# A dilated 7x7 convolution by evaluation points: rows in 3 tiles of 8 outputs from 14 points instead of 4 tiles of 6 from 12

**Profiler page.** The page is one execution under the profiler, slowest core; times in us unless marked ns, Lnnn a source line. Parts: engine busy times, 40 slices in busy tenths (PEclk is TensorE's granted clock), DMA queues, the critical chain, the costliest instruction groups (busy, mean ns, idle before and its releaser), DMA issues. The chain is left out here.

```text
span 999.0 us, 18982 instructions
## 1 busy us (share of the span) xinstructions
PE 927.6 (93%) x7395; PEld 708.7 (71%) x7395; DVE 732.0 (73%) x1817; ACT 543.3 (54%) x985; POOL 147.5 (15%) x165
## 2 busy tenths in 40 slices
PE   2887999999999999979999947999999999999997
PEld 2776666777677667646999934777777777777776
DVE  4797466368647844977579857778978897888877
ACT  4795334435344512223456438576867777686751
POOL 1110000000000010100213221111211121122112
PEclk9998999999999999989999868999999999999999
DMA  9813111004101105454458446354255335424211
GB/s 219 215 48 95 49 48 48 25 5 129 53 25 53 39 24 157 144 161 89 115 151 231 126 127 143 95 126 95 62 152 106 64 80 159 97 53 92 64 33 48
DMA packets 135112, 96.02 MB, mean 96 GB/s; under 512 B 63611, under 2 KB 129548, under 8 KB 134924
## 3 DMA queue, kind: packets, MB, share of 16 engines
q1 hardware_dynamic: 135022, 94.81, 37.1%
HBM read 55.95 MB, written 29.40 MB: 85 GB/s over the span
## 5 line engine op out<-in xcount | busy, mean ns | idle before, releaser
L1273 PE MATMUL pM<-V,U 128*128 128x368 f16 (+3 forms) x2016 | 323.4, 316 | 0.0
L1273 PEld LDWEIGHTS pM<-V,U 128*128 128x128 f16 x2016 | 195.7, 98 | 103.2 <-issue 2.3
L1963 DVE SCALAR_TENSOR_TENSOR gl<-gf,sc,gh 128x384 f16<-128x384 f32 x192 | 147.9, 807 | 51.6 <-ACT gh L1776 51.5
L1785 ACT ACTIVATE gf<-pH,b1c,sc 128x384 f32<-128x384 f32 x192 | 127.8, 669 | 89.2 <-issue 73.4
L2094 PE MATMUL pH<-xT,w1h 128*128 128x384 f16 x768 | 158.2, 329 | 6.9 <-DMA xT<-xs 4.5
L2110 PE MATMUL pY<-w2h,gl 128*128 128x256 f16 x576 | 157.0, 273 | 0.0
L2110 PE MATMUL pY<-w2l,gh 128*128 128x256 f16 x576 | 157.0, 273 | 0.0
L2110 PE MATMUL pY<-w2h,gh 128*128 128x256 f16 x576 | 157.0, 273 | 0.0
L745 ACT CAST V<-pV 128x384 f16<-128x384 f32 x96 | 45.7, 478 | 156.3 <-PE pV L1244 156.3
L901 DVE TENSOR_TENSOR V<-pV,V 128x384 f16<-128x384 f32 x96 | 52.0, 552 | 88.6 <-ACT V L745 88.3
L1776 ACT ACTIVATE gh<-gf,sc 128x384 f16<-128x384 f32 x192 | 115.4, 616 | 0.0
(11 more groups left out here) (259 smaller groups left out, 1335.7 us busy)
## 6 DMA issues: line engine op xcount, KB each, us to landing
xa<-in_xt SPq DMA_DIRECT2D x16, 576.0 KB, 6.6
xs_scratch<-xs SPq DMA_DIRECT2D x16, 576.0 KB, 3.9
tk<-t_scratch SPq DMA_DIRECT2D x24, 384.0 KB, 3.9
out<-o SPq DMA_DIRECT2D x23, 384.0 KB, 2.9
xs<-in_ew SPq DMA_DIRECT2D x16, 512.0 KB, 4.2
U<-xs_scratch SPq DMA_DIRECT2D x16, 480.0 KB, 4.8
w1r<-in_ew SPq DMA_DIRECT2D x8, 512.0 KB, 4.3
w2r<-in_ew SPq DMA_DIRECT2D x8, 512.0 KB, 5.3
```

The lines of the kernel that those rows point to most:

```text
L1273: return nc.tensor.matmul(out[:, :, first:end], U[:, k, hi_u, piece, :], V[:, b % 2, hi_v, k, c, :, first + TILES * d:end + TILES * d], st ...
L1785: nc.scalar.activation(gf[:, (JB * m + j) % GBUFS, :], pH[:, (JB * m + j) % HBUFS, 0:CN], ACT.Gelu, bias=b1c[:, j // FB, j % FB:j % FB + 1 ...
L1963: stt(gl[:, sl, j, :], gf[:, (JB * m + j) % GBUFS, :], scale_of(G_UP), gh[:, sl, j, :], ALU.mult, ALU.subtract).then_inc(g_step, 1)
```

**Old kernel.**

| what | value |
|---|---|
| timed executions | median 1001.24 us, 999.81 to 1005.07 us (3) |
| span of the profiled execution | 999.0 us |
| mean granted TensorE clock | 0.973 |
| TensorE (PE) busy | 927.6 us, 93% |
| VectorE (DVE) busy | 732.0 us, 73% |
| ScalarE (ACT) busy | 543.3 us, 54% |
| convolution products (L1273) | 2016, 323.4 us busy |
| data turns (L1244) | 576 products, 63.8 us busy |

**Computes.**

```python
# x: (4, 256, 48, 48) f32
x = x + conv_attention(ln_c(x))        # ln_c: layer norm over the channels
#   k = conv(x, w1, 7x7, dilation 2, padding 6)      256 -> 128 channels
#   k = relu(k + b1); k = conv(k, w2, 1x1) + b2      128 -> 49
#   k = softmax(relu(batch_norm(k)), over the 49)
#   out = sum over the 49 taps p of shift(x, p) * k[:, p]
t = to_tokens(x)                       # (4, 2304, 256)
t = t + moe(ln_t(t))                   # router on the mean, top 2 of 8 experts
                                       # 256 -> 512 -> gelu -> 256, then layer norm
```

**Change tried.** A tile has 8 outputs, a row 3 tiles, and there are 14 points. A product's full width goes from 4 x 24 x 4 = 384 to 4 x 24 x 3 = 288 columns, and the products per batch from 504 to 588. Each pair of points after the first now updates 8 output slices of 288 elements instead of 6 of 384. The 24 turns of the next batch are spread over the 28 half-slots. The filters take 14 points, so the last two of eight filter groups are read into the homes of the first two once those are turned. Buffers are placed anew.

```diff
-MO = 6
+MO = 8
 TILES = SIDE // MO
-POINTS = [p for a in (1.0, 0.625, 1.5, 0.375, 3.0) for p in (a, -a)] + [0.0]
+POINTS = [p for a in (1.0, 0.53125, 1.65625, 0.28125, 3.15625, 1.15625) for p in (a, -a)] + [0.0]
 NP = len(POINTS) + 1
...
 V_TURNS = CC * NT // 2
 OG = 16
-W_IN_V = 5
+W_HOMES = 6
+UC, VC = 2 * OG * NP, 2 * VCOLS
+W_IN_V = 4
...
-SPLIT_SLOT = {2: 1, 5: 2, 8: 3, 11: 4}
-Y_STEPS = 2 + 8 * (PAIRS - 1) + 2
+SPLIT_SLOT = {2: 1, 6: 2, 9: 3, 12: 4}
+Y_EACH = 2 + MO
+Y_STEPS = 2 + Y_EACH * (PAIRS - 1) + 2
...
-EARLY_SLOTS = {(7, 0): 4, (7, 1): 4, (8, 0): 4, (8, 1): 4, (9, 0): 3, (9, 1): 3, (10, 0): 3, (10, 1): 3, (11, 0): 3, (11, 1): 2}
+EARLY_SLOTS = {(9, 0): 4, (9, 1): 4, (10, 0): 4, (10, 1): 4, (11, 0): 3, (11, 1): 3, (12, 0): 3, (12, 1): 3, (13, 0): 3, (13, 1): 2}
...
+    V_ALL, V_SLOTS = V_TURNS * BI, CC * NP
...
-            homes = ((Vf[0], (0, 0)), (Vf[0], (0, 1)), (Vf[0], (-1, 0)), (Uf, (1, 0)), (Uf, (-1, 1)), (Uf, (1, 1)))
+            homes = ((Vf[0], (0, 0)), (Vf[0], (0, 1)), (Uf, (-1, 0)), (Uf, (-1, 1)), (Uf, (1, 0)), (Uf, (1, 1)))
             for k, (flat, part) in enumerate(homes):
-                home = (0, 0, 0, 2, 2, 2)[k] if g == 0 else 3
+                home = (0, 0, 2, 2, 2, 2)[k] if g == 0 else 3
...
-        at = 5 * UP + G_COLS
-        assert ends[2] + BI * MAP <= at and G_COLS <= UP
+        at = ends[2] + BI * MAP
+        A_FREE = -(-at // UP)
...
-        X_HOMES = [at, at + XT, (NP - 3) * UP, (NP - 2) * UP]
+        ACC = 4 * (B - ADDED) * C
+        acc = Uf[0:TB, at + 2 * XT:at + 2 * XT + ACC].bitcast(F32).rearrange("p (b a c) -> p b a c", a=2, c=C)
+        X_HOMES = [at, at + XT, at + 2 * XT + ACC, at + 3 * XT + ACC]
...
-        wst = ([V[:, 1].rearrange("p b k c i n -> p (b k c i n)").bitcast(F32)[
-                   0:OG * KS, g * KS * C:(g + 1) * KS * C] for g in range(W_IN_V)]
-               + [work[0:OG * KS, g * KS * C:(g + 1) * KS * C] for g in range(OGS - W_IN_V)])
-        Gs = work[0:OG * KS, (OGS - W_IN_V) * KS * C:15 * BW].rearrange("p (a n) -> p a n", a=2)
+        w_homes = ([V[:, 1].rearrange("p b k c i n -> p (b k c i n)").bitcast(F32)[
+                       0:OG * KS, g * KS * C:(g + 1) * KS * C] for g in range(W_IN_V)]
+                   + [work[0:OG * KS, g * KS * C:(g + 1) * KS * C] for g in range(W_HOMES - W_IN_V)])
+        wst = [w_homes[g % W_HOMES] for g in range(OGS)]
...
+        def next_turns(b, k, c):
+            if b == B - 1:
+                return range(0)
+            at = CC * k + c
+            return range(V_ALL * (b + 1) + V_ALL * at // V_SLOTS, V_ALL * (b + 1) + V_ALL * (at + 1) // V_SLOTS)
...
-            for g in range(2, OGS):
+            for g in range(2, W_HOMES):
                 load_w(sp, g)
             for i in range(BI):
                 store_xs(i)
                 load_x(i + XBUFS)
+                if i == 0:
+                    sp.wait_ge(u_turned, U_PAIR)
+                    for g in range(W_HOMES, OGS):
+                        load_w(sp, g)
...
 
             for b in range(B):
                 for k in range(NP):
-                    m = V_TURNS * BI * (b + 1) + 2 * k
-                    if b < B - 1:
+                    for m in next_turns(b, k, 0):
                         v_high(m)
                     if b == 0 and k == 1:
                         act.wait_ge(w2_turned, 2)
@@ -850,8 +868,8 @@
                         copy_m(b, k // 2)
                     if LN_SLOT.get(k - 1) is not None and BI * (b + 1) + LN_SLOT[k - 1] < IMGS:
                         normalise_x(BI * (b + 1) + LN_SLOT[k - 1])
...
             for b in range(B):
                 for k in range(NP):
                     for c in range(CC):
-                        if b < B - 1:
-                            turn_v(V_TURNS * BI * (b + 1) + 2 * k + c)
+                        for m in next_turns(b, k, c):
+                            turn_v(m)
                         conv(b, k, c)
                         if b == 1 and k + c == 0:
                             pe.wait_ge(w2_ready, 1)
```

More of the change, by code:

```diff
@@ L250, in mix_phase @@
         xa = xall[0:TT]
-        work = sb("work", [P, 12 * BW + 2 * MAP], F32)
+        work = sb("work", [P, (6 + MO) * BW + 2 * MAP], F32)
         E = sb("E", [TT, BI, NT * TAPS + EPAD - TAPS], F32)
@@ L257, in mix_phase @@
         Td = sb("Td", [TT, 2, VCOLS], F16)
-        Gt = sb("Gt", [OG * KS, NP * OG], F32)
         st = sb("st", [TT, 2, NT, 6], F32)
@@ L263, in mix_phase @@
         sized = sb("sized", [TT, IMGS, NT], F32)
-        sizes = sb("sizes", [TT, IMGS, NT], F32)
+        sizes_all = sb("sizes", [P, IMGS, NT], F32)
+        sizes = sizes_all[0:TT]
+        bsplit = sizes_all[:, :, :].rearrange("p n t -> p (n t)")[:, 0:TAPS]
         order = sb("order", [TT, TT], F32)
@@ L275, in mix_phase @@
         bias_ones = sb("bias_ones", [P, TT], BF16)
-        bsplit = sb("bsplit", [P, TAPS], F32)
         ones = sb("ones", [P, P], F32)
@@ L280, in mix_phase @@
         sg = sb("sg", [P, PAIRS_OG, 4], F32)
-        dg = sb("dg", [OG * KS, 2, OG * KS], F32)
         back_w = sb("back_w", [CMID, 1], F32)
[L284 to L288, removed]
+        ydata = work[:, 0:MO * BW]
+        sd = work[:, MO * BW:(MO + 4) * BW].rearrange("p (a s n) -> p a s n", a=2, s=2)
+        msb = work[:, (MO + 4) * BW:(MO + 6) * BW].rearrange("p (a n) -> p a n", a=2)
+        aTs = work[0:TAPS, (MO + 6) * BW:].bitcast(F16).rearrange("p (i a n) -> p i a n", i=2, a=2)
+        at = (MO + 6) * BW
         ln_rows = work[0:IMGS * NT, at:at + 2 * TT].rearrange("p (w x) -> p w x", w=2)
@@ L319, in mix_phase @@
               Uf[:, ends[2]:ends[2] + BI * MAP].rearrange("p (i x) -> p i x", i=BI)]
-        at = 5 * UP + G_COLS
-        assert ends[2] + BI * MAP <= at and G_COLS <= UP
+        at = ends[2] + BI * MAP
+        A_FREE = -(-at // UP)
+        assert G_COLS <= UP and ends[0] <= UP * NP and ends[3] + (TSB // 2) * 2 * NB * C <= 2 * NP * CC * BI * ROWT
         XT = 2 * NB * C
-        acc = Uf[0:TB, at + 2 * XT:at + 2 * XT + 4 * (B - ADDED) * C].bitcast(F32).rearrange("p (b a c) -> p b a c", a=2, c=C)
-        X_HOMES = [at, at + XT, (NP - 3) * UP, (NP - 2) * UP]
+        ACC = 4 * (B - ADDED) * C
+        acc = Uf[0:TB, at + 2 * XT:at + 2 * XT + ACC].bitcast(F32).rearrange("p (b a c) -> p b a c", a=2, c=C)
+        X_HOMES = [at, at + XT, at + 2 * XT + ACC, at + 3 * XT + ACC]
         X = [Uf[0:TB, h:h + XT].rearrange("p (t a c) -> p a t c", a=2, t=NB) for h in X_HOMES]
         X_rows = [Uf[0:TB, h:h + XT].rearrange("p (t x) -> p t x", t=NB) for h in X_HOMES]
-        G_FREE, A_FREE, X_FREE = 1, 6, [-(-(h + XT) // UP) for h in X_HOMES]
-        assert at + 4 * XT <= (NP - 3) * UP
+        G_FREE, X_FREE = 1, [-(-(h + XT) // UP) for h in X_HOMES]
+        assert at + 4 * XT + ACC <= (NP - 2) * UP - UP + XT, (at, XT, ACC, UP)
         small = [Uf[:, (NP - 3 + s) * UP + XT:(NP - 2 + s) * UP].bitcast(F32) for s in range(2)]
@@ L463, in halves @@
             return (whole, tile[:, 0:NB - 1, :]), (dram[at + (NB - 1) * TB:at + PIX, :], tile[0:TL, NB - 1, :])
-        wst = ([V[:, 1].rearrange("p b k c i n -> p (b k c i n)").bitcast(F32)[
-                   0:OG * KS, g * KS * C:(g + 1) * KS * C] for g in range(W_IN_V)]
-               + [work[0:OG * KS, g * KS * C:(g + 1) * KS * C] for g in range(OGS - W_IN_V)])
-        Gs = work[0:OG * KS, (OGS - W_IN_V) * KS * C:15 * BW].rearrange("p (a n) -> p a n", a=2)
+        w_homes = ([V[:, 1].rearrange("p b k c i n -> p (b k c i n)").bitcast(F32)[
+                       0:OG * KS, g * KS * C:(g + 1) * KS * C] for g in range(W_IN_V)]
+                   + [work[0:OG * KS, g * KS * C:(g + 1) * KS * C] for g in range(W_HOMES - W_IN_V)])
+        wst = [w_homes[g % W_HOMES] for g in range(OGS)]
+        at = (W_HOMES - W_IN_V) * KS * C
+        Gs = work[0:OG * KS, at:at + UC].rearrange("p (a n) -> p a n", a=2)
+        Gt = work[0:OG * KS, at + UC:at + UC + NP * OG]
+        dg = work[0:OG * KS, at + UC + NP * OG:at + UC + NP * OG + 2 * OG * KS].rearrange("p (a n) -> p a n", a=2)
         spots = U[:, :, :, :, CMID - 2 * OG:CMID].bitcast(F32).rearrange("p k a z n -> p (k a z) n")
@@ L477, in u_in @@
             banks = pA if u % 2 else pM[:, 0:2]
-            return banks[:, :, 0:BW].rearrange("p z (k n) -> p z k n", n=2 * OG)
+            return banks[:, :, 0:UC].rearrange("p z (k n) -> p z k n", n=2 * OG)
         def v_place(m):
@@ L488, in v_in @@
         def v_in(m):
-            return pV[:, m % 2, 0:BW].rearrange("p (k x) -> p k x", k=NP)
+            return pV[:, m % 2, 0:VC].rearrange("p (k x) -> p k x", k=NP)
+        def next_turns(b, k, c):
[3 more added lines that the diff above has]
+            return range(V_ALL * (b + 1) + V_ALL * at // V_SLOTS, V_ALL * (b + 1) + V_ALL * (at + 1) // V_SLOTS)
         def y_pair(b, p):
-            return b * Y_STEPS + (2 if p == 0 else 8 * p - 4)
+            return b * Y_STEPS + (2 if p == 0 else Y_EACH * (p - 1) + 4)
         def shifted(b, i):
```

(16 more changed lines are left out.)

**Outcome.** New time over old: 0.9953, so close to no change.

The changed kernel takes 997.6 us (median of 18 runs, 992.18 to 1002.77) against 1001.22 us before (18 runs, 998.93 to 1005.64). The ratio is 0.9953, with a 95% interval of 0.9938 to 0.9969: some 4 us faster, where 28 were forecast. The profiled spans are nearly equal, 998.8 and 999.0 us, so they show well what offset what; the medians differ by 3.6 us. The profiled execution of the changed kernel belongs to its longer ones: executions at a mean granted clock of 0.964 took 992.2 to 994.1 us, those at 0.956 took 1000.2 to 1002.8 us, and the profile shows 0.956.

What follows compares the result with a forecast made beforehand. The prediction took TensorE to bound the convolution: 40 us saved by shorter products, less 4 us in the prologue, 1 or 2 us in each of batches 1 and 2, and 5 us of last-batch stalls, left 28 us: 973 us (964 to 986).

Steps and rivals of the forecast that it cites:

- The gain of 40 us from shorter products: Convolution on TensorE: products of about 114 ns save 10.5 us in each of three batches and 9 us in the fourth.
- The prologue, put at 4 us more: Before the convolution: 28 tap turns and their evictions grow by a sixth; with smaller data turns, 4 us more.
- VectorE's added work, put at some 3 us a batch: Convolution batches: combinations go from 36 to 54 but are shorter, some 3 us more VectorE work per batch.
- VectorE's bursts in batches 1 and 2: VectorE about 80% busy there, in bursts, expected to cost TensorE 1 or 2 us in each batch.
- The last batch, put at 9 us less and 5 us of stalls: Fourth convolution batch: 76.3 becomes 67.2 us, with 5 us of stalls from early VectorE work beside expert loads.
- The strongest way to end slower: VectorE's queue and expert loads pace every batch: 10 us per batch, 6 in the prologue, 1007 us; slower given 0.03.

**Why the prediction was wrong.**

The forecast was 973 us (964 to 986); the kernel took 997.6 us against 1001.2 before. The main cause of the measured outcome: the batches became too short for the work that VectorE and ScalarE do in them in their fixed order, so TensorE waited, and behind the longer waits its clock fell. In the four convolution batches its idle time rose from 9.6 to 29.7 us, so by 20 us. Its busy time fell by 24 us and not by the 40 forecast; by the granted clock (0.96, 0.96, 0.96 and 0.92 against 0.98, 1.00, 1.00 and 0.97), some 14 of the missing 16 us are lower clock. What was left of the 40 us is 4.

- **The gain of 40 us from shorter products: right for the single product, a little high for the batch.** A product was put at 114 ns and takes 115, a half-slot's products at 2.40 us and take 2.42, a data turn at 0.43 us and takes 0.43. With most waits removed by three edits (both queue orders, a quarter of the expert maximum, and a quarter of most combinations) the kernel takes 968.7 us, and TensorE is busy for 85.2 us in batch 1 at full clock, against 94.8 before: 9.6 of the 10.5 us forecast.
- **The prologue, put at 4 us more: the work grew as forecast, the time did not.** TensorE was busy 3.8 us longer in it (64.8 against 60.9 us); tap turns take 1.55 us (forecast 1.5), VectorE's evictions 1.09 us (1.1). But TensorE reached the first convolution product only 0.4 us later, at 94.25 instead of 93.83 us. Before, the stage ended in a wait of 4.4 us for the next images and a turn; after, no turn stands there and the wait is 2.8 us.
- **VectorE's added work, put at some 3 us a batch: right in batches 1 and 2** (67.17 against 64.12 us busy in batch 1, 62.84 against 59.22 in batch 2). A pair's updates went from 2.90 us for six to 3.09 us for eight.
- **VectorE's bursts in batches 1 and 2, expected to cost TensorE 1 or 2 us each: this step failed.** Each of these batches lost 6.0 us more to idle time and about 3.8 us to the clock (0.96 over 95 us), together nearly all of the 10.5 us saved. Batch 0, which was given no such term, became 6.4 us shorter and not 10.5. The prediction had measured the pressure by the batch's average, 67 of 85 us, and seen 20% of slack. But the slack does not lie where the burst is: between 210.4 and 217.1 us, VectorE ran combinations and softmax without a gap, while from 212.15 us on a turned buffer stood ready for it. In the kernel before the same sequence took as long, from 222.1 to 228.8 us, and no turn waited, for TensorE asked for a turn every 3.7 us and not every 2.9. A second way was not seen at all: VectorE's late statistics held GpSimd, GpSimd held ScalarE for 5.6 us, and ScalarE's evictions stood behind that.
- **No term for the clock: this failed too.** Every price was taken at full clock, though waits were expected. Products behind the 2.15 us wait in batch 1 were spaced 176 ns instead of 115.
- **The last batch, put at 9 us less and 5 us of stalls: wrong in its total.** It became 1.6 us longer. Its idle time rose by 5.6 us, and its clock fell from 0.97 to 0.92, about 5 us more. So the stalls had about their forecast size, and the clock behind them was the part left out. VectorE was already busy 74.5 of 102 us there; with a quarter of the expert maximum left to it, the batch fell from 103.6 to 93.6 us, and the kernel to 988.9 us.
- **The strongest way to end slower was largely the right mechanism.** It said that VectorE's longer queue and the expert loads would set the pace of every batch and cost 10 us in each, and 6 in the prologue. Batches 1 to 3 did end 10.6 to 11.1 us above their length without stalls, batch 0 only 4.1 us, and the prologue took 0.4 us. That the expert loads had a part in it is not shown: TensorE's waits in the last batch end with VectorE. A slower kernel was given 3 chances in 100, and so was one within half a percent, which is what came.
- The attention sums, which the change hardly touches, took 126.1 instead of 123.1 us; their clock was 0.86 instead of 0.88, which is those 3 us. Why it fell there was not tried.

The runs isolate the queues. With only ScalarE's eviction moved ahead of the normalising operations, the kernel took 988.9 us; with only VectorE's moved ahead of softmax and statistics, 993.4 us, as the wait through ScalarE grew to 4 us; with both, 985.5 us and full clock in batches 1 and 2, at 90.2 us each. With the quarter of the expert maximum besides, 977.4 us. What was then left of data-turn waits went when most of the combinations were cut, in 968.7 us. Of the 10.7 us by which batch 1 exceeded the 84.35 us that the forecast gave it without stalls, the orders gave back 4.8 us and the cut combinations another 3.0. Of the last 3 us, 2.1 are idle time, 1.6 of it one wait for a turned attention map. How much of the 3.0 us is the added pair's and how much was there in any case was not separated.

The Trainium skill, "TensorE: Matmul & The Clock Gate", section "A second HAM failure mode: psum-queue depth-cycling", tells of a kernel in which TensorE pauses briefly and often between groups of products, so that the clock swings between its two levels and throughput drops though the products are as fast as elsewhere. The trace agrees in part. The clock does swing: 21 products take 2.42 us, and 3.69 us behind a wait. But brief pauses alone did not lower it here: with both orders altered, batch 1 had six waits of up to 1.6 us, 4.4 us in all, at a granted clock of 1.00. The same page states, under "Architectural detail: the array is 16× 32×32, not 1× 128×128", that ScalarE and VectorE take their queues strictly in order; that agrees with the eviction that stood ready at 212.15 us and ran at 217.12.

**What to carry to other kernels.**

When the bound engine's part of a period shrinks, compare the longest unbroken stretch of each helper's queue with the new spacing of the requests it must answer, and not its busy share with the period. Then place short operations that free a buffer of the bound engine ahead of long ones that nobody waits for, on every engine of the chain: here that alone was worth 12 of the 25 us by which the forecast was missed, with no work removed. And price the longer waits of TensorE with the half-clock stretch that can follow them: behind waits of 2.1 us and more, 21 products here mostly took 3.6 to 4.7 us instead of 2.4.

**What was not expected of the hardware.**

- Whether the clock falls goes with the length of the waits and not with the density of the products. With the waits in batches 1 and 2 at most 1.6 us each, 4.4 us in all, the granted clock stayed at 1.00; with three waits of 2.15, 1.10 and 2.28 us it was 0.96. It is not certain at a given length. In the seven traces of the changed kernel and its edits, TensorE waited 2.1 us or longer 33 times from the first convolution product to the last; the clock fell behind 28 of these waits and not behind the other five (2.11, 2.29, 2.79 twice and 3.20 us). Behind waits of 1.0 to 1.7 us it fell twice, both times behind the one of 1.70 us in the last batch, and not behind that wait in the four other traces that have it. Executions of one kernel differ in this: the 18 of the changed kernel had mean clocks from 0.956 to 0.964 and took from 1002.8 to 992.2 us.
- An update on VectorE of 288 instead of 384 elements takes 0.39 instead of 0.48 us in a row of such (3.09 / 8, 2.90 / 6), about 1 ns an element, with some 0.1 us that does not shrink. Eight short ones cost a little more than six long ones.
